# Router coefficients spread by DMA through DRAM, and applied to silu's output on GpSimd

### Which function is being tuned?

```python
router_probs = softmax(einsum('bsh,he->bse', x, router))     # 8 experts
topk_probs, topk_idx = top_k(router_probs, 2)
coef = sum(one_hot(topk_idx, E) * topk_probs[..., None], axis=2)   # (b*s, 8)
gate = einsum('th,ehd->etd', x_flat, experts_gate)           # d = 64
up = einsum('th,ehd->etd', x_flat, experts_up)
expert_out = einsum('etd,edh->eth', silu(gate) * up, experts_down)
routed = einsum('eth,te->th', expert_out, coef)
y = routed + shared_out                                      # shared expert, width 128, no coef
```

### Which lines change?

The coefficients of a batch (128 rows x 8 tiles x 8 experts) are transposed once by TensorE into 64 partitions of 128, copied to SBUF by VectorE, stored to DRAM by a DMA, and read back by eight DMAs that repeat each expert's row over 64 partitions. Where they land, the head buffers q, k and v of attention are no longer in use. GpSimd multiplies silu's output by them in place, and VectorE then multiplies by up once. Steps V and C of each group are gone from the texts; C now stands once for each batch, and the routing steps J stand earlier.

```diff
@@ -95,11 +95,11 @@
         7: "L 2 1"},
 }
 LAST = """
-E 0; T' 5 0; I' 7; J 0 0; N' 7; J 0 1; A' 0 0 1; T' 6 1; T' 6 0; A' 0 1 2; A' 0 2 4; T' 5 1; T' 7 1; T' 7 0
-O' 0; J 0 2; U 0; J 0 3; A' 1 0 8; J 0 4; G 1 0; V 1; V 2; V 3; V 4; O' 1; G 1 1; F 1 0; U 1; H 0; F 1 1; M 3 0
-M 3 1; C 1; Z 3
+E 0; T' 5 0; I' 7; J 0 0; N' 7; J 0 1; A' 0 0 1; T' 6 1; T' 6 0; J 0 2; A' 0 1 2; A' 0 2 4; J 0 3; T' 5 1; T' 7 1
+T' 7 0; O' 0; J 0 4; U 0; A' 1 0 4; C 0; A' 1 4 8; G 1 0; O' 1; G 1 1; F 1 0; U 1; H 0; F 1 1; M 3 0
+M 3 1; Z 3
 """
-BETWEEN = {3: "Y 3 0; Y 3 1", 4: "L 3 0; L 3 1", 5: "J 1 0; E 1; J 1 1; J 1 2", 9: "J 1 3; J 1 4"}
+BETWEEN = {3: "Y 3 0; Y 3 1", 4: "L 3 0; L 3 1", 5: "J 1 0; E 1; J 1 1; J 1 2", 6: "J 1 3; J 1 4", 7: "C 1"}
 RING_STEPS = "TPRLFECB"
 SPLIT_STEPS = "TPRL"
 
@@ -116,10 +116,6 @@
     for i in range(GROUPS + 3):
         if i < GROUPS:
             out.append(f"U {i}")
-            if i % PAIRS:
-                out.append(f"C {i}")
-                if i + PAIRS < GROUPS:
-                    out.append(f"V {i + PAIRS}")
         if 0 <= i - 1 < GROUPS:
             out.append(f"H {i - 1}")
         if 0 <= i - 2 < GROUPS:
@@ -256,17 +252,19 @@
         def silu_buf(i):
             return probs[:, 0, (i % 2) * BLOCK:(i % 2 + 1) * BLOCK]
 
-        def gated_buf(i):
-            return probs[:, 1, (i % 2) * BLOCK:(i % 2 + 1) * BLOCK]
-
         def act_buf(i):
             return probs[:, 2, (i % 2) * BLOCK:(i % 2 + 1) * BLOCK]
 
         def act_hl(i):
             return [probsT[1][s][:, i % TILES, :] for s in (0, 1)]
 
-        def coef_buf(i):
-            return rotated[:, 2 * (i % 4):2 * (i % 4) + 2, :].rearrange("p a (t d) -> p (a t) d", d=P)
+        coef_in = [[k_hl[0][0], k_hl[0][1], v_hl[0][0], v_hl[0][1]], [q_hl[1][0], q_hl[1][1], k_hl[1][0], k_hl[1][1]]]
+        coefT = rotated[0:TILES * E, 0:B, 0:P]
+        coef_rows = nc.dram_tensor("coef_rows", (B, TILES * E, P), F32, kind="Internal").ap()
+
+        def coef_wide(b, g):
+            part = coef_in[b][g][:]
+            return (part if len(part.shape) == 2 else part.rearrange("p t m -> p (t m)")).bitcast(F32)
 
         def yT(j):
             return probs[:, 3, (j % 2) * BLOCK:(j % 2 + 1) * BLOCK]
@@ -320,7 +318,10 @@
         route_steps = sem("route_steps")
         route_exp = sem("route_exp")
         tie_ready = sem("tie_ready")
-        coef_spread = sem("coef_spread")
+        coef_turned = sem("coef_turned")
+        coef_stored = sem("coef_stored")
+        coef_loaded = [sem(f"coef_loaded{b}") for b in range(B)]
+        silu_scaled = sem("silu_scaled")
         gate_filled = sem("gate_filled")
         up_filled = sem("up_filled")
         silu_ready = sem("silu_ready")
@@ -402,11 +403,27 @@
             sp.dma_start(causal_f, causal).then_inc(tables_loaded, 16)
             sp.dma_start(st_qk[:, 1:H, :], w_qk[:, 1:H, :]).then_inc(qk_rest_loaded, 16)
             sp.dma_start(rows[:, 1], x[1].rearrange("(t p) m -> p t m", p=P)).then_inc(x_last_loaded, 16)
+
+            def load_coefs(b):
+
+                sp.wait_ge(coef_turned, b + 1)
+                sp.dma_start(coef_rows[b], coefT[:, b, :]).then_inc(coef_stored, 16)
+                sp.wait_ge(coef_stored, 16 * (b + 1))
+                for g in range(EPAIRS):
+                    for half in range(2):
+                        src = bass.AP(coef_rows.tensor, coef_rows[b, 2 * g + half].offset,
+                                      [[0, P // 2], [E * P, TILES], [1, P]])
+                        dst = coef_wide(b, g)[half * P // 2:(half + 1) * P // 2, :].rearrange("p (t m) -> p t m", m=P)
+                        sp.dma_start(dst, src).then_inc(coef_loaded[b], 16)
+
+            load_coefs(0)
             for j in range(B * NBLK):
                 b, k = divmod(j, NBLK)
                 wait_ring(sp, ring_done, None, ("B", j))
                 sp.dma_start(out[b].rearrange("(k t p) m -> k p t m", p=P, t=TPB)[k],
                              rows[:, b, tiles_of(k), :]).then_inc(stored, 16)
+                if j == 0:
+                    load_coefs(1)
             sp.wait_ge(stored, 16 * B * NBLK)
 
 
@@ -470,17 +487,13 @@
                 pool.tensor_scalar(probs[:, t % 4, 0:w], probs[:, t % 4, 0:w], inv_sum[:, t:t + 1], 1.0,
                                    ALU.mult, ALU.mult).then_inc(probs_ready, 1)
 
-            def spread_coef(i):
+            def scale_silu(i):
 
                 b, k, g = group(i)
-                c = coef_index(i)
-                pool.wait_ge(route_steps, ROUTE * (b + 1))
-                if c >= EPAIRS:
-                    wait_ring(pool, ring_filled, None, ("C", i - PAIRS))
+                pool.wait_ge(coef_loaded[b], 16 * E)
+                pool.wait_ge(silu_ready, i + 1)
                 pool.sem_inc(pool_waits, 1)
-                pool.tensor_scalar(coef_buf(c).rearrange("p t (e d) -> p t e d", e=2),
-                                   view(coef[:, b, TPB * k, 2 * g:2 * g + 2], [[E, TPB], [1, 2], [0, P // 2]]),
-                                   1.0, 1.0, ALU.mult, ALU.mult).then_inc(coef_spread, 1)
+                pool.tensor_tensor(silu_buf(i), silu_buf(i), coef_wide(b, g)[:, cols_of(k)], ALU.mult).then_inc(silu_scaled, 1)
 
             def walk(p, text, n):
                 for step in steps(text, n):
@@ -495,8 +508,8 @@
                         split_rest()
                     elif name == "Z":
                         rstd_step(*of)
-                    elif name == "V":
-                        spread_coef(*of)
+                    elif name == "U" and of[0] % PAIRS:
+                        scale_silu(*of)
 
             all_stages(pool, walk)
 
@@ -586,10 +599,7 @@
                 act.activation(silu_buf(i), ps[:, i % 2, :], ACT.Silu).then_inc(silu_ready, 1)
 
             def activation_hi(i):
-                if i % PAIRS:
-                    wait_ring(act, ring_done, None, ("C", i))
-                else:
-                    act.wait_ge(gated_ready, i + 1)
+                act.wait_ge(gated_ready, i + 1)
                 act.copy(act_hl(i)[0], act_buf(i)).then_inc(act_hi_ready, 1)
 
             def gate_output(j):
@@ -810,19 +820,22 @@
 
             def gate_times_up(i):
 
-                routed = i % PAIRS > 0
                 dve.wait_ge(up_filled, i + 1)
-                dve.wait_ge(silu_ready, i + 1)
+                if i % PAIRS:
+                    dve.wait_ge(silu_scaled, coef_index(i) + 1)
+                else:
+                    dve.wait_ge(silu_ready, i + 1)
                 if i >= 2:
                     dve.wait_ge(act_lo_ready, i - 1)
-                dve.tensor_tensor(gated_buf(i) if routed else act_buf(i), silu_buf(i), ps[:, 2 + i % 2, :],
-                                  ALU.mult).then_inc(gated_ready, 1)
-
-            def times_coef(i):
-                unit = ("C", i)
-                dve.wait_ge(gated_ready, i + 1)
+                dve.tensor_tensor(act_buf(i), silu_buf(i), ps[:, 2 + i % 2, :], ALU.mult).then_inc(gated_ready, 1)
+
+            def turn_coefs(b):
+
+                unit = ("C", b)
                 wait_ring(dve, ring_filled, None, unit)
-                dve.tensor_tensor(act_buf(i), gated_buf(i), bank_of(unit), ALU.mult).then_inc(ring_done, 1)
+                dve.tensor_copy(coefT[:, b, :], bank_of(unit)[0:TILES * E, 0:P]).then_inc(ring_done, 1)
+                wait_ring(dve, ring_done, None, unit)
+                dve.sem_inc(coef_turned, 1)
 
             def activation_lo(i):
                 hi, lo = act_hl(i)
@@ -865,7 +878,7 @@
                     elif name == "U":
                         gate_times_up(*of)
                     elif name == "C":
-                        times_coef(*of)
+                        turn_coefs(*of)
                     elif name == "H":
                         activation_lo(*of)
                     elif name == "B":
@@ -943,9 +956,9 @@
                         ins = pe.matmul(bank[:, E * t:E * (t + 1)], hT[:, P * t:P * (t + 1)], router_sb[:], start=(t == 0),
                                         stop=(t == TILES - 1), skip_group_check=True)
                 elif kind == "C":
-                    c = coef_index(of[0])
-                    pe.wait_ge(coef_spread, c + 1)
-                    ins = turn(bank, [coef_buf(c)[:, t, :] for t in range(TPB)])
+                    b, = of
+                    pe.wait_ge(route_steps, ROUTE * (b + 1))
+                    ins = pe.transpose(bank[0:TILES * E, 0:P], coef[:, b].rearrange("p t e -> p (t e)"), ident[:])
                 elif kind == "B":
                     pe.wait_ge(yT_ready, of[0] + 1)
                     ins = turn(bank, [yT(of[0])[:, P * t:P * (t + 1)] for t in range(TPB)])
```

### What did one profiled run look like?

One profiled execution on the slowest core, in us unless ns is written; L12 is line 12 of the kernel. 1 busy time (PEld: TensorE's weight loads), 2 busy tenths in 40 slices (PEclk: granted clock), 3 DMA queues, 4 the chain that ended last, 5 costly groups with the idle time before them and its releaser, 6 DMA issues.

```text
span 514.5 us, 10399 instructions
## 1 busy us (share of the span) xinstructions
PE 469.9 (91%) x2864; PEld 401.0 (78%) x2864; DVE 414.3 (81%) x1023; ACT 328.7 (64%) x845; POOL 303.2 (59%) x416
## 2 busy tenths in 40 slices
PE   3857899999999999999999999999999998988995
PEld 2646688888888879788878787888888876777784
DVE  3888788788888787878787878797878798999875
ACT  1755566676867676767676767667776756537442
POOL 4359658585757676657667676768585844140300
PEclk9968799999999999999999999999999999999999
DMA  8300000000000000000000000000000000000001
GB/s 289 135 0 3 0 2 1 2 1 0 0 0 0 0 0 0 0 1 2 1 1 2 2 1 1 0 0 0 0 0 0 0 1 1 1 1 0 22 22 41
DMA packets 5918, 6.85 MB, mean 13 GB/s; under 512 B 448, under 2 KB 4928, under 8 KB 5888
## 3 DMA queue, kind: packets, MB, share of 16 engines
q1 hardware_dynamic: 5200, 4.07, 2.4%
q0 software_dynamic: 544, 2.04, 1.0%
q10 hardware_dynamic: 144, 0.39, 0.3%
HBM read 5.44 MB, written 1.05 MB: 13 GB/s over the span
## 4 chain that ended last, share of the span: by engine, by line
PE 76%; DVE 13%; issue 4%; ACT 3%; POOL 2%; DMA 2%; DVEq 0%; POOLq 0%; ACTq 0%
PE ps L892 56%; PE ps L906 17%; DVE probsT_lo L733 3%; DMA probs<-in_w_o 2%; PE ps L970 2%; DVE normed L690 1%; DVE rotated L740 1%; DVE neg_max L697 1%; DVE v_lo L717 1%; ACT v_hi L566 1%; PE ps L943 1%; DVE probs L818 1%; DVE probs L825 1%; DVE cos_part L715 1%; DVE probsT_lo L830 1%
## 5 line engine op out<-in xcount | busy, mean ns | idle before, releaser
L470 POOL TENSOR_SCALAR probs<-probs,inv_sum 128x128 f32<-128x128 f32 (+7 forms) x128 | 97.3, 760 | 81.4 <-DVE inv_sum L702 81.4
L457 POOL TENSOR_TENSOR sin_part<-qk_raw,sin_sb 128x256 f32<-128x256 f32 x128 | 94.5, 738 | 49.1 <-ACT v_hi L566 48.4
L733 DVE TENSOR_TENSOR probsT_lo<-ps,probsT_hi 128x512 fp32r<-128x512 f32 (+2 forms) x192 | 103.7, 548 | 11.5 <-ACT probsT_hi L575 11.3
L575 ACT CAST probsT_hi<-ps 128x512 fp32r<-128x512 f32 (+2 forms) x192 | 91.6, 486 | 31.9 <-PE ps L906 30.5
L553 ACT ACTIVATE probs<-ps,neg_max 128x128 f32<-128x128 f32 (+7 forms) x128 | 96.3, 753 | 20.8 <-DVE neg_max L697 20.8
L906 PE MATMUL ps<-ident,probs 128*128 128x128 f32 x592 | 99.5, 278 | 10.0 <-DVE v_lo L717 8.2
L697 DVE TENSOR_REDUCE neg_max<-ps 128x1 f32<-128x128 f32 (+7 forms) x128 | 96.0, 750 | 11.2 <-PE ps L970 11.2
L463 POOL TENSOR_TENSOR rotated<-cos_part,sin_part 128x256 f32<-128x256 f32 x120 | 89.5, 746 | 13.0 <-DVE v_lo L717 4.7
L565 ACT COPY qk_raw<-ps 128x256 f32<-128x256 f32 x128 | 47.8, 374 | 67.3 <-PE ps L892 64.9
L715 DVE TENSOR_TENSOR cos_part<-ps,cos_sb 128x256 f32<-128x256 f32 x128 | 54.0, 422 | 43.4 <-ACT v_hi L566 42.4
L906 PEld LDWEIGHTS ps<-ident,probs 128*128 128x128 f32 x592 | 68.5, 142 | 19.9 <-DVE v_lo L717 12.1
(11 more groups left out here) (124 smaller groups left out, 879.9 us busy)
## 6 DMA issues: line engine op xcount, KB each, us to landing
rows<-in_x SPq DMA_DIRECT2D x2, 512.0 KB, 9.8
out_dram<-rows SPq DMA_DIRECT2D x4, 256.0 KB, 2.3
probs<-in_w_qk SPq DMA_DIRECT2D x1, 896.0 KB, 12.9
attnT<-in_w_gate_up POOLq DMA_DIRECT2D x1, 640.0 KB, 10.0
probs<-in_w_vT POOLq DMA_DIRECT2D x1, 512.0 KB, 6.5
probs<-in_w_o POOLq DMA_DIRECT2D x1, 512.0 KB, 9.1
sin_sb<-in_sin_t SPq DMA_DIRECT2D x1, 512.0 KB, 10.5
hT<-in_w_mod ACTq DMA_DIRECT2D x1, 384.0 KB, 4.5
```

The source lines that it names most:

```text
L457: pool.tensor_tensor(view(sin_part[:, t % 2, :], [[D, 2], [HALF, 2], [1, HALF]]), swapped, view(sin_sb[:, t, :], [[0, 2], [HALF, 2], [1, H ...
L470: pool.tensor_scalar(probs[:, t % 4, 0:w], probs[:, t % 4, 0:w], inv_sum[:, t:t + 1], 1.0, ALU.mult, ALU.mult).then_inc(probs_ready, 1)
L575: act.copy(probsT[t // TPB][0][:, j0:j0 + k, P * (t % TPB):P * (t % TPB + 1)], bank[:, 0:k * P].rearrange("p (j i) -> p j i", i=P)).then_i ...
L733: dve.tensor_tensor(lo, bank[:, 0:k * P].rearrange("p (j i) -> p j i", i=P), hi.bitcast(F32), ALU.subtract).then_inc(ring_done, 1)
```

### What were the times without the change?

| | |
|---|---|
| time, median of 3 | 514.94 us (514.73 to 515.24) |
| profiled execution, its span | 514.5 us |
| busy: TensorE / VectorE / ScalarE / GpSimd | 469.9 / 414.3 / 328.7 / 303.2 us |
| chain that ended last: TensorE / VectorE / issue | 76% / 13% / 4% |
| busy in 453.5 to 465.0 (11.50 us): TensorE / VectorE / GpSimd | 9.13 / 11.23 / 4.17 us |
| busy in 465.0 to 474.6 (9.60 us): TensorE / VectorE / GpSimd | 8.95 / 8.56 / 0.00 us |
| stores of the output, 256 KB each, from issue to landing | 2.3 us |

### What was predicted before the run?

It took TensorE as the bound of the expert stage and summed 514.9 + 10.3 (batch 0's wait) - 6.2 (transposes saved) + 4 (GpSimd's multiply in the chain) + 4 (batch 1's wait) = 527 us, range 518 to 533.

### Did it help?

Change in run time: +7.3%.

| | before | after |
|---|---|---|
| time, median | 515.09 us (4 runs, 514.73 to 515.76) | 552.83 us (4 runs, 551.52 to 553.88) |
| ratio to before, 95% interval | | 1.0725 (1.071 to 1.0739) |
| profiled execution, its span | 514.5 us | 550.9 us |
| busy: TensorE / VectorE / ScalarE / GpSimd | 469.9 / 414.3 / 328.7 / 303.2 us | 470.3 / 405.8 / 329.4 / 314.3 us |

The kernel became slower by 37.7 us. Almost no busy time was added; TensorE's even holds fewer products, some of them at half clock. What was added is idle time.

The account below looks back on a forecast made before the run.

Parts of the forecast that it names:

- the two waits: Expert stage, waits for the coefficient loads: first down product +10.3 us for batch 0, and +4 us for batch 1.
- When the coefficients can leave: End of attention: turned coefficients ready at about 452.2 us, then a store of 2 us before any load.
- The transfer of the loads: Coefficient loads after the store: 2.1 MB at 343 GB/s, 6.1 us, plus some 2 us to start and land.
- Batch 0's wait: Start of expert stage: VectorE, in order, waits at group 1, moving the first down product to about 466, +10.3 us.
- Batch 1's wait: Before group 11: load begins 8 us ahead but takes 12 with the multiply, +4 us.
- GpSimd in the chain: Each group: GpSimd's multiply adds 1.3 us to the chain, about 2.45 us a group, not 2.1; some +4 us.
- The saving of 6.2 us: Expert stage: sixteen coefficient transpose sets leave TensorE, 7.0 us, about 6.2 of it behind the first down product.
- The order of the routing steps: End of attention: routing steps ahead of VectorE's last attention work, used to time the store; no cost in the sum.

### Why was the prediction wrong?

It gave 527 us, 518 to 533, and "slower" with a chance of 0.93. The direction held; 552.83 us lies 20 us above the upper end of the range. The main cause of the measured outcome is the wait for the spread coefficients: with GpSimd multiplying by a table that is always there, and all transfers still made, the kernel took 528.9 us, 24 us less. The second is GpSimd's multiply in the chain of each group: with VectorE multiplying instead, and the waits in place, it took 543.3 us, 9.5 less; with both undone 518.8 us, so the two add. What is left is 3.7 us over the kernel before, where the prediction had a saving of 6.2: only 0.4 us of that saving was seen in the stage, a large part of which VectorE held, and the new order of the routing steps had a cost of its own. With the old place of the routing steps as well the kernel took 516.4 us, 1.2 more than before, though TensorE's sets of transposes in the groups are gone.

Against the forecast the measured time is 25.8 us too long, and three steps share this: the two waits gave 24 us, not 14.3; GpSimd's multiply 9.5 to 10, not 4; and the transposes and the new order of the steps together +3.7, not -6.2. The first and the third weigh about the same.

- **When the coefficients can leave.** The prediction put the turned coefficients at about 452.2 us and the store at 2 us. The trace has the store at 452.12 and the first load 1.83 us later. The times came out right, in part by luck: in the profiled execution batch 0's router products, which the change doesn't touch, began 1.8 us earlier than in that of the kernel before.
- **The transfer of the loads, the step that failed first.** It put 2.1 MB at 343 GB/s, the rate of the opening loads, so 6.1 us and 2 to start and land. It took 14.7 and 14.8 us from the first issue to the end of GpSimd's wait for the last (453.95 to 468.69 and 502.06 to 516.89), or about 142 GB/s. The packets account for most of it. The queue of these transfers carried 5200 packets and 4.07 MB before, and 13808 and 8.33 MB after; their time rose from 2.4% of 16 engines' span to 6.4%. That is 8608 packets of 495 bytes on average at 43 ns each, against 38 ns for 783 bytes before. A row of one expert and tile is 512 bytes, repeated for 64 partitions, so the loads of a batch are 4096 packets. The time of a packet hardly follows its bytes here. The row for the estimate was that of the queue, not the peak of GB/s: 4096 packets x 38 ns / 16 engines is 9.7 us by the trace before, and 11 us by the 43 ns of the trace after, against the 6.1 of the prediction. Whether reading the same rows over and over adds to the cost was not separated from their size. The Trainium skill's page "DMA: Bandwidth & Descriptors" gives, in the section "Anatomy of one DMA — SWDGE (gpsimd) path", 2.0 us plus the bytes over 436 GB/s for one DMA of that path; as an estimate that would be 6.8 us for the 2.1 MB of these hardware-queue loads, and the measured 14.7 us decides. The table in its "Specifications" names 512 bytes as the least size for line rate; here the rate over rows of that size was at most 195 GB/s with the DMA engines full, against 343 for the opening loads, so for these loads the trace does not agree that line rate is reached.
- **Batch 0's wait.** The prediction let the first down product wait behind group 1's multiply, since VectorE works in order, and moved it by 10.3 us. The path was right; measured 15.6 (455.91 to 471.50). The difference is mainly the transfer's, which was 6.6 us longer than the 8.1 of the sum. When each pair of experts waited for its own two loads only, the kernel took 537.2 us (533.5 to 539.3): some 15.6 us of the two waits were transfer that the next group did not need.
- **Batch 1's wait.** It gave 4 us, from 8 us of time and 12 of transfer and multiply. VectorE waited for 12.04 us. From the issue of the store to the end of the multiply it was 18.2 us (499.94 to 518.15), and VectorE was through with all it could do without these coefficients 6.3 us after that issue (506.21). So again the transfer was the longer part of the miss, and the time to cover it was shorter than the 8 us.
- **GpSimd in the chain.** It sized the multiply at 1.3 us (measured 1.26) and its effect at 4 us, by a pace of 2.45 us a group instead of 2.1; for the 16 routed groups this pace alone would have been 5.6 us. The term measured 9.5 to 10.1, by putting the multiply on VectorE instead. Without the waits, five groups and one set of output transposes took 13.43 us with GpSimd multiplying and 11.57 with VectorE; before they took 12.69. It also missed that GpSimd works in order: batch 1's reciprocal root stood ahead of group 2's multiply, waited for VectorE's statistics, and TensorE was idle for 5.38 us behind it (1.77 us at the same place before).
- **The saving of 6.2 us.** It was taken whole, because a set of transposes stood on the chain with 0.44 us in a stretch where TensorE was the bound. There five groups did become 1.12 us shorter once VectorE multiplied. But over the stage, from the first down product to that of the last group but one, it was 51.57 us with no waits and VectorE multiplying, and 51.97 before: 0.4 us shorter. TensorE was busy for 3.3 us less and idle for 2.9 us more, 7.1 instead of 4.2. For some 13 us of the first half the chain that ended last stood on VectorE, with batch 1's routing steps and the multiplies of the groups, and there TensorE's savings bought nothing.
- **The order of the routing steps**, which the prediction used to time the store and put at no cost. With it TensorE was idle for 2.9 us near the end of attention, waiting for VectorE behind its routing steps, and products behind ran at half clock; with the steps in their old place the first down product came 4.9 us sooner after batch 0's router products (18.3 us, not 23.2). In that run the whole gained only 2.4 us, because it put the transpose of batch 1's coefficients right behind the last routing step, where TensorE waited for 2.91 us. The 1.2 us by which it stays behind the kernel before are thus in part that wait; what an order without it would give was not run.
- **The clock**, which the prediction left out. After the two waits the granted clock was 0.50, the lower of its levels (1.2 GHz), until 484 and 525 us. The Trainium skill's page "TensorE: Matmul & The Clock Gate", Part 1, says that the clock falls to half when TensorE idles; the trace agrees, with 14.20 and 10.8 us idle ahead of the 0.50. But with TensorE kept busy over both waits, and its clock at 1.00 from 455 to 475 and from 505 to 525, the time was 552.7 us against 552.8: behind the first wait VectorE and GpSimd held the work, and what was gained behind the second was lost again to half clock at the end. So the half clock behind the waits adds no term of its own. The half clock at the end of attention is another case: it is part of the 4.9 us of the new order.

The sum, as it should have been: 515.1 + 24 (waits) + 9.5 to 10 (GpSimd in the chain) + 3.7 (new order, and transposes gone with almost no gain) = 552.5 or so; measured 552.8. The terms are differences between runs that lead from one kernel to the other, so they have to add up; what speaks for them is that the waits cost 24.0 us with GpSimd multiplying and 24.5 with VectorE, and the multiply 9.5 with the waits and 10.1 without.

### What carries over to other kernels?

A round trip through DRAM in front of a consumer has to be sized by its packets as well as its bytes, and by the last of the loads that the consumer waits for: here splitting one semaphore of eight loads into four gave back 15.6 of 24 us. Moving work to an idle engine cost time here, because that engine was put between two others of a chain without slack, and because something ahead of it in its order had to wait. And what an engine saves in a stretch where it is full is not saved in another: look at each stretch for what holds it. Steps that are moved earlier to start a transfer sooner push back the work that they now stand in front of, and this belongs in the sum.

### What did the runs show of the hardware?

- 8 loads of 256 KB each in rows of 512 bytes, from the same 32 KB in DRAM, took 14.7 and 14.8 us, with the DMA engines' share at 0.89 to 1.07 in the full stretches and 172 to 195 GB/s; the opening loads moved 343 GB/s at a share of 0.97. Whether the repeated reading of the same rows adds to the cost of small packets was not separated.
- The queue was slow to take the loads: the first four were issued in 2.6 us, the last four took 5.2 us (456.65 to 461.8), as these rows of the changed kernel's SyncE queue show:

```profile
453.95 1.30 SPq L417 DMA_DIRECT2D k_hi<-coef_rows  x2
455.29 1.31 SPq L417 DMA_DIRECT2D k_lo<-coef_rows  x2
456.65 2.77 SPq L417 DMA_DIRECT2D v_hi<-coef_rows  x2
459.46 2.36 SPq L417 DMA_DIRECT2D v_lo<-coef_rows  x2
```

- Keeping the clock up through a wait can bring nothing: 58 and 42 products without use held it at 1.00 over both waits, and the time changed by 0.1 us. From batch 0's router products to the first down product it was not free: with no waits and VectorE multiplying, TensorE was busy there for 19.70 us at a mean clock of 0.85 with the new order of the steps, and for 16.88 us at 1.00 with the old one, for the same work, and twelve of the slowed products stand on the chain that ended last with 5.49 us.
- The profiled executions of the changed kernel and of its six variants all began batch 0's router products 1.5 to 2.6 us ahead of the one of before (434.9 to 436.0, and 437.5), though no instruction of a text up to there was changed. The gap is there at the first scores of the second head (62.8 us, and 64.5 before), behind stretches in which the granted clock differs (1.00 against 0.83 from 42 to 48 us). Of before there is one trace, and what set it off was not tried; so differences of 1 or 2 us between this kernel and its variants, read from one trace each, are not certain.
